# A fourth split unit in the input projection, and the first turn two K tiles later

**Profile.** One profiled execution on the slowest core, in us unless ns is written; L12 is line 12 of the kernel. 1 busy time (PEld: TensorE's weight loads), 2 busy tenths in 40 slices (PEclk: granted clock), 3 DMA queues, 4 the chain that ended last, 5 costly groups with the idle time before them and its releaser, 6 DMA issues.

```text
span 356.0 us, 5112 instructions
## 1 busy us (share of the span) xinstructions
PE 323.4 (91%) x1930; PEld 213.8 (60%) x1930; DVE 270.2 (76%) x375; ACT 205.8 (58%) x403; POOL 108.6 (31%) x75
## 2 busy tenths in 40 slices
PE   0687999999789999999899897999999998898996
PEld 0344574654466666667557785786333777787794
DVE  1877787767778999999784998995634999875381
ACT  1984654168999999997624645471013576451250
POOL 2510100042988999999400020202000110400000
PEclk9999999999899999999999999999999999999999
DMA  6999999945003012363489698689999994000001
GB/s 239 424 423 418 423 335 421 386 150 184 32 0 118 3 27 95 112 248 118 119 270 375 249 425 333 218 332 373 417 427 419 422 421 176 2 2 2 0 3 59
DMA packets 12967, 81.85 MB, mean 230 GB/s; under 512 B 2109, under 2 KB 2365, under 8 KB 3661
## 3 DMA queue, kind: packets, MB, share of 16 engines
q1 hardware_dynamic: 11614, 78.23, 56.0%
q10 hardware_dynamic: 1296, 3.22, 2.7%
q0 software_dynamic: 32, 0.07, 0.1%
HBM read 80.86 MB, written 0.52 MB: 229 GB/s over the span
## 4 chain that ended last, share of the span: by engine, by line
PE 44%; DVE 16%; issue 2%; ACT 2%; POOL 1%; DVEq 0%
PE psum L1020 8%; PE psum L1312 8%; PE psum L1027 4%; PE psum L1197 4%; PE psum L1157 4%; DVE rounded L1768 4%; PE psum L1232 3%; PE psum L1081 3%; PE psum L977 2%; PE psum L1439 2%; PE psum L1474 2%; DVE arena L1706 1%; DVE arena_halves L1776 1%; PE psum L1455 1%; PE psum L1463 1%
## 5 line engine op out<-in xcount | busy, mean ns | idle before, releaser
L805 ACT ACTIVATE arena<-arena 128x126 f32<-128x126 f32 x256 | 76.0, 395 | 0.3 <-DVE plain L1706 0.3
L640 POOL TENSOR_TENSOR arena<-arena 128x1024 f32<-128x1024 f32 x21 | 49.8, 2380 | 11.8 <-DVE arena L1706 10.0
L1081 PE MATMUL psum<-ring,hT 128*128 128x512 f32 x104 | 51.1, 614 | 0.8 <-ACT hT L706 0.8
L1706 DVE TENSOR_TENSOR_SCAN arena<-arena,psum 128x1024 f32<-128x1024 f32 x22 | 49.7, 2274 | 1.7 <-PE psum L1157 1.3
L579 POOL TENSOR_TENSOR small<-small 128x1 f32<-128x1 f32 x6 | 9.6, 1607 | 132.6 <-DVE small L1523 127.1
L1768 DVE TENSOR_TENSOR rounded<-ring,rounded 128x2048 fp32r<-128x2048 f32 x16 | 36.5, 2285 | 9.1 <-ACT rounded L832 9.1
L832 ACT ACTIVATE rounded<-ring 128x2048 fp32r<-128x2048 f32 x16 | 30.6, 1913 | 16.9 <-PE psum L1027 9.5
L1197 PEld LDWEIGHTS psum<-ident,arena 128*128 128x128 f32 x256 | 29.3, 142 | 13.1 <-issue 12.4
L1197 PE MATMUL psum<-ident,arena 128*128 128x128 f32 x256 | 34.0, 277 | 0.0
L1157 PE MATMUL psum<-rounded 64*128 64x512 f32 x192 | 30.9, 426 | 1.3 <-DVE plain L1706 0.7
L1081 PEld LDWEIGHTS psum<-ring,hT 128*128 128x128 f32 x104 | 18.0, 193 | 17.6 <-issue 16.5
(11 more groups left out here) (242 smaller groups left out, 574.3 us busy)
## 6 DMA issues: line engine op xcount, KB each, us to landing
ring<-in_w_in SPq DMA_DIRECT2D x16, 1024.0 KB, 15.2
ring<-in_ctx SPq DMA_DIRECT2D x13, 1024.0 KB, 10.1
ring<-in_w_out SPq DMA_DIRECT2D x8, 1024.0 KB, 4.9
ring<-in_ctx_t SPq DMA_DIRECT2D x7, 1024.0 KB, 5.5
ring<-in_w_base SPq DMA_DIRECT2D x4, 1024.0 KB, 6.6
ring<-in_x_wk SPq DMA_DIRECT2D x4, 1024.0 KB, 9.8
ring<-in_a_wo SPq DMA_DIRECT2D x4, 1024.0 KB, 12.6
ring<-in_x_wq SPq DMA_DIRECT2D x3, 1024.0 KB, 9.0
```

Source lines behind the costliest of these rows:

```text
L640: pool.tensor_tensor(product[s % STATES].rearrange("p (n b t) -> p b n t", n=HN, b=B), state[s % STATES].rearrange("p (b n t) -> p b n t", ...
L805: last = act.activation(to, of, ACT.Exp, scale=a_par[:, k, state_no:state_no + 1])
L1081: last = pe.matmul(psum[:, proj_bank(j), :], hT[:, k, :], slot(w_in + u)[:, k % UK, :], **at)
L1706: dve.tensor_tensor_scan(state[s % STATES], dA[:, s % 3, :], psum[:, p:p + 2, :].rearrange("p a b -> p (a b)"), 0.0, ALU.mult, ALU.add).th ...
```

**Timings so far.**

| | before |
|---|---|
| time, median of 3 runs (lowest to highest) | 358.38 us (357.75 to 360.85) |
| profiled execution: its time, its span | 357.8 us, 356.0 us |
| busy: TensorE (PE), VectorE (DVE), ScalarE (ACT), GpSimd (POOL) | 323.4, 270.2, 205.8, 108.6 us |
| float32 products of the projection, L1081 | 51.1 us, 104 products |
| granted TensorE clock, mean | 0.995 |

**Computes.**

```python
def _L0_attn_ref(hidden_states, W_in, conv_w, conv_b, Wx, ...):
    proj = hidden_states @ W_in.T
    u, gate = jnp.split(proj, 2, axis=-1)
    x = jnp.transpose(u, (0, 2, 1))
    x = jax.lax.conv_general_dilated(x, conv_w[:, None, :], window_strides=(1,), padding=[(K - 1, 0)], ...)
    u = jax.nn.silu(jnp.transpose(x, (0, 2, 1)) + conv_b)
    ssm_p = u @ Wx.T
    dt, Bm, Cm = jnp.split(ssm_p, [R, R + N], axis=-1)
...
x = x + _L0_xattn_ref(_layernorm(x, axis=-1), ctx_4096, ...)
x = x + _L0_attn_ref(_layernorm(x, axis=-1), ...)
x = x + _L0_ffn_ref(_layernorm(x, axis=-1), ...)
x = x + _L1_xattn_ref(_layernorm(x, axis=-1), ctx_4096, ...)
x = x + _L1_attn_ref(_layernorm(x, axis=-1), ...)
x = x + _L1_ffn_ref(_layernorm(x, axis=-1), ...)
```

**Patch.** Unit 5, the second half of block 2, becomes a split unit as well. Its high and low tiles go where those of unit 2 were, so ScalarE's pass for it waits until the first turn is done. The first turn moves from K tile 2 to K tile 4 of block 1, behind the last product that reads unit 2's tiles. The two new passes stand right behind those for unit 4, ahead of the first convolution.

```diff
--- before.py
+++ after.py
@@ -46,7 +46,7 @@
 STATES = 3
 QUAD = 4
 
-U_SPLIT = (2, 3, 4)
+U_SPLIT = (2, 3, 4, 5)
 
 
 Z_AT = (2, 6)
@@ -219,7 +219,7 @@
             rounded[:, 2 * UNIT:4 * UNIT], rounded[:, 0:2 * UNIT], arena_r[:, 11392:11392 + 2 * UNIT])]
 
 
-        u_halves = [unit_halves[n] for n in (1, 0, 2)]
+        u_halves = [unit_halves[n] for n in (1, 0, 2, 1)]
 
         w_ar = carve(arena, 0, KT, NE * RANK + NE)
         lora_b = carve(arena, 1088, D)
@@ -713,6 +713,8 @@
 
                 n = first["w_in"] + U_SPLIT[m]
                 arrived(act, n)
+                if m == 3:
+                    act.wait_ge(projT_psum, 1)
                 act.activation(u_halves[m][:, 0, :, :], slot(n), ACT.Copy).then_inc(u_unit_high, 1)
 
             u_high(0)
@@ -774,6 +776,7 @@
 
             proj_copy(0)
             u_high(2)
+            u_high(3)
             last_tap(0)
             for j in range(1, 3):
                 proj_copy(j)
@@ -1160,7 +1163,7 @@
 
             for j in range(NG):
                 for k in range(KT):
-                    if j and k == 2:
+                    if j and k == (UK if j == 1 else 2):
                         turn(j - 1)
                     w_in_product(j, k)
             gate_products(1)
@@ -1638,6 +1641,7 @@
             step(dve.tensor_scalar(small[:, 320:416], small[:, 320:416], 0.5, None, ALU.mult))
             conv_in(0)
             u_low(2)
+            u_low(3)
             conv(0)
             conv_in(1)
             silu(0)
```

**Estimate beforehand.** The prediction took VectorE's chain, ending in the small projection's last product, as the bound: 1.36 (later turn) + 2.29 (new pass) = 3.65 us, less 1.2 of waits, gives 2.4; 358.4 + 2.4 = 360.8 us, 8 in 10 between 358.9 and 362.4.

**Effect.** Slower: a run takes 0.61% more time than it did.

The changed kernel takes 360.52 us (median of 20 runs, 359.68 to 362.58) against 358.28 us before, measured beside it: a ratio of 1.0061, 95% interval 1.0049 to 1.0074. That is 2.2 us slower. The profiled execution took 360.27 us with a span of 358.5 us.

A forecast was written before the change was run, and what follows sets the result against it.

The forecast's parts named there:

- TensorE hands the pace to VectorE: Where the change acts, TensorE sets the pace first, then VectorE's copy, taps and gating, awaited by the small projection's last product.
- TensorE's gain: Unit 5's twelve split products take about 2.7 us against 3.5 for eight plain, saving some 0.75 us before later turns.
- TensorE's wait for the third unit: Third split unit's rounding ends near 47.9 us instead of 46.6; TensorE, taking it at 47.28, waits about 0.7 us.
- VectorE's delay: First convolution on VectorE starts 3.65 us later: 1.36 from the later first turn plus 2.29 for the new rounding pass.
- the sum: First convolution 3.65 us later, less 1.2 swallowed, puts the small projection's last product 2.4 us later; 358.4 + 2.4 = 360.8 us.
- VectorE's two waits: VectorE's waits for TensorE ahead of the third and fourth copies, 0.61 and 0.62 us, swallow 1.2 us of the delay.
- its 2.4 us: Delay of the small projection's last product, 3.65 - 1.2 = 2.4 us, with nothing behind it getting shorter.
- strongest way to no loss: Delay swallowed behind the scan, where full-rate loads may set the pace, or TensorE sets the pace again; then 357.8 us.
- TensorE set the pace again: Alternative in which TensorE, ahead by its saved 0.75 us, sets the pace again; then 357.8 us.

**Why the prediction was right, and where it was off.**

**The cause.** The change is slower because VectorE, whose chain of four convolutions and gates sets when the small projection ends, begins that chain 3.50 us later. Of this, 2.20 us are the new rounding pass (from its start at 47.80 to the first convolution at 50.00), and 1.3 us the later first turn, whose copy starts at 44.99 instead of 43.66. VectorE's spare waits take 1.23 us off, and some 0.24 more go at the last product, so the result of the small projection is 2.03 us late. The pass is the greater part: without it alone the kernel took 358.87 us, 0.40 us above before, where the change is 2.24 us above. But the loss needs both parts: with the fourth unit split in a place of its own and the first turn left where it was, the kernel took 359.25 us, only 0.78 us above before. ScalarE's new pass costs nothing at the first convolution as long as VectorE's is there: by the trace of the changed kernel, the taps behind it end at 46.80 + 1.63 = 48.43, ahead of 50.00. What remained without VectorE's pass went when ScalarE's was put behind the first taps, which gave 358.20 us, not distinguishable from the kernel before.

**Which engine sets the pace.** The prediction said that TensorE hands the pace to VectorE at the end of the projection. It held: in the changed kernel TensorE waits 1.16 us for VectorE before the last product of the small projection, and VectorE no longer waits for TensorE ahead of its copies. The chain is not VectorE's work alone: ahead of the second and the third convolution VectorE waits 1.00 us each for ScalarE's taps, which stand behind a tanh that waits for VectorE's previous convolution. The Trainium skill, Perfetto Trace Analysis, section Optimization Strategies, says to work on the engine that TensorE waits for; the trace agrees, since VectorE, which got more work here, is the engine that TensorE waits 1.16 us for.

**TensorE's gain.** The prediction gave the split products 0.75 us and counted them as lost. Twelve products took 2.72 us; eight plain ones take 3.43 by the distance between starts (twelve of them from 50.69 to the turn at 55.84), so the saving is 0.71 and the size was about right. With unit 5 multiplied plainly and all else as in the change, the kernel took 360.63 us, not distinguishable from 360.52: the saving bought nothing. The prediction's reason was that TensorE's wait for the third unit, foreseen as 0.7 us and measured as 47.99 - 47.28 = 0.71, eats it. That is true of the trace but is not the whole reason. A second wait, which the prediction did not have, follows: ahead of the third turn TensorE is idle for 0.49 us for ScalarE's copy of the block, which ScalarE makes only after the tanh and the taps that wait for VectorE's convolution. And with the unit split in a place of its own and the turn left alone, the first wait was absent and TensorE came to the third turn 0.63 us ahead of before (55.21 us), and the result of the small projection still came 0.77 us late. Only where VectorE's chain was not the later one did the saving count: without VectorE's pass and with ScalarE's behind the first taps, it made good TensorE's wait for the third unit. On the products themselves: the Trainium skill, FP8 and Floating Point Precision, section TensorE Precision Notes, says that true float32 goes through the array in four passes. The trace agrees: two plain products of 0.43 us for a K tile against 0.227 us for one rounded product is 3.8 to 1, and three rounded products save about a fifth.

**VectorE's delay.** The prediction had the first convolution 3.65 us later, by 1.36 for the turn and 2.29 for the pass. It was 50.00 - 46.50 = 3.50; the sum took the pass at its duration, where 2.20 us lie between its start and the next one's. It had VectorE's two waits, 0.61 and 0.62 us, swallow 1.2 of that. The last product's first weight load came 2.27 us later, so 1.23 was swallowed: 0.70 at each of the two copies (2.80 us late, then 2.10), with 0.17 lost again behind the second. This swallowing happens once, and that is why the two parts don't add up: the later turn alone put the result 0.68 us back (there by TensorE's delay, the greater of the two), the split alone 0.77, both together 2.03.

**What was off.** First, the prediction had the last product wait for exactly VectorE's gating, and let its 2.4 us go through whole. The first weight load came 2.27 us late, but the copy of the result only 2.03. Before, the products could not follow their load at once, since TensorE was still in two plain products: the load came at 70.35 us, the products at 70.70. After, TensorE had stood idle, both came at 72.62, and VectorE got the result 1.22 us after its gating instead of 1.47. That was a third bit of slack, some 0.24 us, which the sum did not take off. Second, the sum left ScalarE's new pass out. In the changed kernel it hides behind VectorE's; when VectorE's was taken away, the first convolution waited 0.67 us for ScalarE's taps. It was expected that taking it away would bring the last product to within 0.3 us of before, and it stayed 0.89 us behind, so removing VectorE's pass alone does not give back its whole length. The predicted time of 360.8 us was 0.3 us above the measured one. Part of that closeness is luck: the sum had 2.4 us where the result of the small projection is 2.03 late, and the time is 2.24 longer. Where these other 0.2 us come from is not shown; they are inside the interval of the measured ratio, 1.8 to 2.7 us.

**The other way out.** The prediction's strongest way to no loss, a delay swallowed behind the scan, did not come: the first scan starts 2.04 us later and the time is 2.24 us longer. Nor did TensorE set the pace again: it waits for VectorE ahead of the last product.

**What to carry to other kernels.**

Before giving another engine work that saves TensorE time, find which engine's chain ends the stage, and where the new work stands in that engine's order. Slack is spent once: add the delays of a change on the chain first, then take off the waits that the chain still had. Two parts of a change can each look cheap alone because each spends the same slack, here 0.57 and 0.78 us alone and 2.24 us together. A pass that two engines share costs on both, and taking one away can show the other behind it.

**What was not expected.**

The profiled execution scatters late in the span. In the run without VectorE's pass and with ScalarE's moved, the result of the small projection came 0.08 us early, and yet VectorE's last operation started at 353.86 us, against 352.85 before, while the median of its 12 runs was 0.29 us below before. The profiled execution of that kernel took 358.83 us, above its median of 358.20; that of the kernel before took 357.8, below its own of 358.28. So for a change of this size a mark close behind the stage and the median of many runs agree, and the end of a single profile does not.
